# Attention and a top-2 mixture of experts: tiles ordered by rank, rows stored plainly and gathered back

**Profiler page.** The page is one execution under the profiler, slowest core; times in us unless marked ns, Lnnn a source line. Parts: engine busy times, 40 slices in busy tenths (PEclk is TensorE's granted clock), DMA queues, the critical chain, the costliest instruction groups (busy, mean ns, idle before and its releaser), DMA issues. The chain is left out here.

```text
span 703.6 us, 11849 instructions
## 1 busy us (share of the span) xinstructions
PE 548.7 (78%) x2977; PEld 439.0 (62%) x2977; DVE 484.9 (69%) x1523; ACT 261.1 (37%) x502; POOL 454.6 (65%) x346
## 2 busy tenths in 40 slices
PE   3999999999999999630399978869696969888700
PEld 2778777777877777520288766658584858666500
DVE  6676888888788887653199667858595858676600
ACT  3444333333333332220156635426264445445200
POOL 3332576766667777576035678786887776887865
PEclk9998999999899999655599989989898989999855
DMA  7334222222222222113768868878798777876333
GB/s 270 106 89 136 66 83 78 82 77 78 75 73 82 63 66 64 48 59 113 280 199 248 226 136 213 207 148 218 146 241 186 182 182 186 196 185 150 35 26 26
DMA packets 72483, 93.65 MB, mean 133 GB/s; under 512 B 12673, under 2 KB 57729, under 8 KB 67330
## 3 DMA queue, kind: packets, MB, share of 16 engines
q1 hardware_dynamic: 45890, 74.05, 32.2%
q0 software_dynamic: 26560, 19.22, 19.3%
HBM read 25.90 MB, written 26.18 MB: 74 GB/s over the span
## 5 line engine op out<-in xcount | busy, mean ns | idle before, releaser
L726 POOL DMA_INDIRECT out_x<-yo,tok x156 | 252.1, 1616 | 115.4 <-DVE yo L1026 55.0
L677 POOL DMA_INDIRECT rows_in<-yrow,slots x128 | 124.6, 973 | 56.9 <-issue 33.7
L1039 DVE TENSOR_TENSOR hl<-hf,hh 128x512 fp32r<-128x512 f32 x156 | 108.1, 693 | 5.4
L647 ACT ACTIVATE hf<-qp,bst 128x512 f32<-128x512 f32 x104 | 71.7, 689 | 104.6 <-PE qp L401 85.2
L1037 DVE CAST hh<-hf 128x512 fp32r<-128x512 f32 x156 | 69.1, 443 | 13.9 <-ACT hf L647 12.3
L1024 DVE CAST tok<-tok_f 128x4 uint32<-128x4 f32 x39 | 7.6, 194 | 72.4 <-DMA out_x<-yo,tok 72.2
L647 ACT ACTIVATE hf<-kvp,bst 128x512 f32<-128x512 f32 x52 | 35.8, 689 | 44.8 <-PE kvp L401 39.7
L699 POOL TENSOR_TENSOR rs<-ve,half 128x8 f32<-128x8 f32 x20 | 36.1, 1806 | 24.1 <-DVE ve L775 23.1
L399 PE MATMUL qp<-xT_h,wst 128*128 128x512 f32 x104 | 47.3, 454 | 1.5 <-DVE xT_l L1005 1.5
L582 ACT ACTIVATE yrow<-x,nb,rs 128x128 f32<-128x128 f32 x64 | 26.4, 483 | 51.2 <-DVE nb L901 45.2
L394 PE MATMUL rows<-first_sb,xg 128*128 128x128 f32 x156 | 24.2, 279 | 24.6 <-DMA xg<-rows_in 24.6
(11 more groups left out here) (175 smaller groups left out, 1504.8 us busy)
## 6 DMA issues: line engine op xcount, KB each, us to landing
wst<-wres SPq DMA_DIRECT2D x39, 1024.0 KB
xg<-rows_in SPq DMA_DIRECT2D x39, 274.0 KB
xin<-in_x SPq DMA_DIRECT2D x16, 256.0 KB
wraw<-in_w_experts SPq DMA_DIRECT2D x8, 512.0 KB, 4.6
xre<-in_x SPq DMA_DIRECT2D x16, 256.0 KB
out_x<-x SPq DMA_DIRECT2D x16, 256.0 KB
out_x<-yo,tok POOLq DMA_INDIRECT x156
rows_in<-tail SPq DMA_DIRECT2D x9, 274.0 KB, 3.6
```

The costliest lines, as they stand in the source:

```text
L647: nc.scalar.activation(hf[c][:], hbank(t, c)[:], ACT.Silu, bias=bst[t.buf][:, c:c + 1]).then_inc(s["h_silu"], 1)
L677: nc.gpsimd.indirect_dma_start(rows_in, bass.IndirectOffsetOnAxis(ap=slots[o][:, k, j:j + 1], axis=0), rows_of(f, o)[:, j, :], None).then_ ...
L726: nc.gpsimd.indirect_dma_start(out, bass.IndirectOffsetOnAxis(ap=tok[t.buf][:, j:j + 1], axis=0), yo[t.buf][:, j, :], None, compute_op=ALU ...
L1039: nc.vector.tensor_tensor(hl[c][:], hf[c][:], hh[c][:].bitcast(F32), ALU.subtract).then_inc(s["h_low"], 1)
```

**Old kernel.**

| | us |
|---|---|
| median of three runs | 703.59 |
| the profiled execution's own time | 705.48 |
| its span in the profile | 703.6 |
| TensorE matmul busy | 548.7 (78%) |
| VectorE busy | 484.9 (69%) |
| GpSimd busy | 454.6 (65%) |
| ScalarE busy | 261.1 (37%) |

**Computes.**

```python
x = x + attention(layernorm(x))   # 8 heads of 16
x = x + experts(layernorm(x))     # 8 experts, the best 2 of each token

def attention(x):                 # linear attention with rotary q and k
    q, k, v, gate = x @ Wq.T, x @ Wk.T, x @ Wv.T, x @ Wg.T
    num = scale * q @ (k.T @ v) + v.sum()          # per head
    den = scale * q @ k.sum() + 512
    o = num / den + depthwise_conv5(v, lepe_w, lepe_b)
    return (o * gate) @ Wo.T

def experts(x):
    probs = softmax(x @ gate_w.T)
    out = 0
    for e in range(8):            # w1: 128 x 512, w2: 512 x 128
        y = silu(x @ w1[e] + b1[e]) @ w2[e] + b2[e]
        out += y * (probs[..., e] if e is in the token's top 2 else 0)
    return out
```

**Patch.** The expert tiles are ordered by rank first and expert second: the first 512 rows of every expert, then the next 512 of every expert. A tile's weighed rows are no longer accumulated into the output but stored by one plain DMA into `rows_out`, at the place the rows have in the experts' regions (dummy tiles go to a place of their own). For each block of 512 tokens GpSimd waits until the tiles that it needs are stored (counted in groups of three tiles), gathers the two rows of each token by eight indirect DMAs, adds both to the residual and stores the block. The residual stays on chip in `xres` (128 x 64 x 128), x is loaded once, and the residual store and second load are gone. `rows_out` (71,680 rows of 512 bytes) is cleared in 28 pieces, and the loads of experts 2 to 7 are issued between those pieces on the same queue. The weighing moves from VectorE to ScalarE. Rows lose the token number; expert weights and biases share one block. A ring of six buffers holds the rows to scatter. The tile table is made with small matmuls. All loops are unrolled.

```diff
+N_CLEAR = 28
+CLEAR = OUT_ROWS // P * D // N_CLEAR
...
+    rows_out = nc.dram_tensor("rows_out", (OUT_ROWS, D), F32, kind="Internal").ap()
...
@@ sync
-            pipeline(sp, step)
+            def clear(n):
+                sp.dma_start(pieces[:, n * CLEAR:(n + 1) * CLEAR].rearrange("p (n w) -> p n w", w=TSUB * D),
+                             zeros.unsqueeze(1).to_broadcast([P, CLEAR // (TSUB * D), TSUB * D])).then_inc(s["clear_in"], 16)
+
+            for n in range(N_CLEAR):
+                clear(n)
+                if n % 4 == 3 and n // 4 + 2 < E:
+                    load_expert(n // 4 + 2)
...
+            def store_rows(t):
+                r = sp.value_load(tout[0:1, t:t + 1], min_val=0, max_val=DUMP * TS + (NBUF - 1) * TS)
+                after(sp, "yo_ready", t + 1)
+                sp.dma_start(rows_out[bass.ds(r, TS), :].rearrange("(p j) w -> p j w", p=P), yo[t % NBUF][:]
+                             ).then_inc(s[f"stored{t % NBUF}"], 16)
...
@@ scalar
+            for i in range(-LEAD, NB + LAG):
+                step(i, i % 2)
...
+            def weigh(t):
+                after(act, "wv_ready", t + 1)
+                after(act, f"stored{t % NBUF}", t // NBUF * 16, alone=True)
+                after(act, "yo_tr", t + 1)
+                for j in range(TSUB):
+                    last = nc.scalar.activation(yo[t % NBUF][:, j, :], TY[:, j * D:(j + 1) * D], ACT.Copy,
+                                                scale=wv[t % NBUF][:, j:j + 1])
+                last.then_inc(s["yo_ready"], 1)
...
@@ gpsimd
-                for j in range(TSUB):
-                    nc.gpsimd.indirect_dma_start(
-                        out, bass.IndirectOffsetOnAxis(ap=tok[t.buf][:, j:j + 1], axis=0),
-                        yo[t.buf][:, j, :], None, compute_op=ALU.add).then_inc(s[f"summed{t.buf}"], 16)
+            def gather(b):
+                stored = pool.value_load(need_u[b:b + 1, 0:1], min_val=16, max_val=N_GROUPS * 16)
+                for k in range(NBUF):
+                    after_tiles = s[f"stored{k}"]
+                    pool.wait_ge(after_tiles, stored)
+                    pool.nop(nofuse=True)
+                after(pool, "combined", b - 1, alone=True)
+                for k in range(TOP_K):
+                    for j in range(SUB):
+                        nc.gpsimd.indirect_dma_start(
+                            got[b % 2][:, k, j, :], None, rows_out,
+                            bass.IndirectOffsetOnAxis(ap=slots[:, b, k, j:j + 1], axis=0)).then_inc(s[f"got{b % 2}"], 16)
+
+            def combine(b):
+                after(pool, f"got{b % 2}", fills(b, 2) * (TOP_K * SUB * 16), alone=True)
+                nc.gpsimd.tensor_tensor(batch(xres, b), batch(xres, b), got[b % 2][:, 0], ALU.add).then_inc(s["added"], 1)
+                after(pool, "added", b + 1)
+                nc.gpsimd.tensor_tensor(batch(xres, b), batch(xres, b), got[b % 2][:, 1], ALU.add).then_inc(s["combined"], 1)
+                after(pool, "combined", b + 1, alone=True)
+                nc.gpsimd.dma_start(batch(ov, b), batch(xres, b)).then_inc(s["out_in"], 16)
+
+            pool.wait_ge(s["need_ready"], 1)
+            for b in range(NB):
+                if b == NB - 1:
+                    combine(b - 1)
+                gather(b)
+                if 0 < b < NB - 1:
+                    combine(b - 1)
+            combine(NB - 1)
```

More of the change, by code:

```diff
@@ L37 @@
 N_TILES = (TOP_K * N_TOK + E * (TS - 1)) // TS
-W_AT, ID_AT = D, D + E
-ROW = D + E + 1
+ROW = D + E
 WPACK = 2 * F
 BPACK = FC + 1 + E
+WBLOCK = 2 * WPACK + BPACK
 NBUF = 3
+N_GROUPS = N_TILES // NBUF
 DOWN_LAG = 2
-N_COUNT = N_TOK // TS
 LEAD, LAG = 2, 5
-LOOP_FROM, LOOP_TO = 6, 11
-OWN_ROWS = 7
+N_YROW = 6
+ROUNDS = N_TOK // TS
+RE = ROUNDS * E
+REGION = CAP // TS
+DUMP = E * REGION
+OUT_ROWS = (DUMP + 4) * TS
+N_CLEAR = 28
+CLEAR = OUT_ROWS // P * D // N_CLEAR
 N_PROJ = 5
@@ L81, in part @@
             return whole[:, at:at + widths[name]]
+        xres = sb("xres", [P, NB * SUB, D])
+        wres = sb("wres", [P, E, WBLOCK], F32R)
+        first_sb = sb("first_sb", [P, sum(FIRST.values())])
+        table_sb = sb("table_sb", [P, sum(TABLE.values())])
         wproj = part(first_sb, FIRST, "w_proj").rearrange("p (n d) -> p n d", n=N_PROJ)
         idn = part(first_sb, FIRST, "ident")
[L85 to L100, removed]
+        entry_e = part(table_sb, TABLE, "entry_e")
+        entry_from = part(table_sb, TABLE, "entry_from")
+        entry_val = part(table_sb, TABLE, "entry_val")
+        tile_no = part(table_sb, TABLE, "tile_no")
+        group_no = part(table_sb, TABLE, "group_no")
+        dump_row = part(table_sb, TABLE, "dump_row")
         bef16 = sb("bef16", [P, P], BF16)
@@ L137, in build @@
         msum = sb("msum", [P, E])
-        macc = sb("macc", [P, E])
-        macc16 = sb("macc16", [P, E], BF16)
+        cum16 = sb("cum16", [P, NB, E], BF16)
         rk = sb("rk", [P, SUB, E])
         slot_f = sb("slot_f", [P, TOP_K, SUB])
-        slots = [sb(f"slots{i}", [P, TOP_K, SUB], U32) for i in range(2)]
-        cnt = sb("cnt", [1, E])
+        slots = sb("slots", [P, NB, TOP_K, SUB], U32)
+        cum_sel = sb("cum_sel", [P, NB, E])
+        cum = sb("cum", [P, NB])
         fill_at = sb("fill_at", [1, E], U32)
[L147 to L153, removed]
+        val16 = sb("val16", [P, 2], BF16)
+        valid = sb("valid", [P, 1])
+        valid16 = sb("valid16", [P, 1], BF16)
+        pos = sb("pos", [P, 1])
+        pos1 = sb("pos1", [P, 1])
+        pick16 = sb("pick16", [P, N_TILES], BF16)
+        until = sb("until", [P, NB])
         trow_f = sb("trow_f", [1, N_TILES])
-        texp_f = sb("texp_f", [1, N_TILES])
+        tdump = sb("tdump", [1, N_TILES])
         trow = sb("trow", [1, N_TILES], U32)
+        tout = sb("tout", [1, N_TILES], U32)
         texp = sb("texp", [1, N_TILES], U32)
[L158 to L161, removed]
+        need = sb("need", [NB, 1])
+        need_g = sb("need_g", [NB, N_GROUPS])
+        need_s = sb("need_s", [NB, 1])
+        need_u = sb("need_u", [NB, 1], U32)
         attention = ExitStack()
@@ L167, in sa @@
             return attention.enter_context(nc.sbuf_tensor(name, shape, dt))
+        second_sb = sa("second_sb", [P, sum(SECOND.values())])
+        lrows = part(second_sb, SECOND, "lepe_rows").rearrange("p (t d) -> p t d", t=TAPS)
+        cosT = part(second_sb, SECOND, "cos_t")
+        sinT = part(second_sb, SECOND, "sin_t")
+        hmask = part(second_sb, SECOND, "head_mask")
+        wo = part(second_sb, SECOND, "w_o")
+        lb = part(second_sb, SECOND, "lepe_b")
+        gateT = part(second_sb, SECOND, "gate_t")
+        rankw = part(second_sb, SECOND, "rank_w").rearrange("p (j e) -> p j e", j=SUB)
+        reg0 = part(second_sb, SECOND, "region").rearrange("p (j e) -> p j e", j=SUB)
+        bef = part(second_sb, SECOND, "before")
+        wproj_h = sa("wproj_h", [P, N_PROJ, D], F32R)
+        wproj_l = sa("wproj_l", [P, N_PROJ, D], F32R)
+        wconv = sa("wconv", [P, TAPS, D])
+        wconv_h = sa("wconv_h", [P, TAPS, D], F32R)
+        wconv_l = sa("wconv_l", [P, TAPS, D], F32R)
         wraw = [sa(f"wraw{i}", [P, WPACK]) for i in range(2)]
-        xin = [sa(f"xin{i}", [P, SUB, D]) for i in range(2)]
-        xre = [sa(f"xre{i}", [P, SUB, D]) for i in range(2)]
         xn = sa("xn", [P, SUB, D])
@@ L218, in build, with w_part, b_part @@
         yo = [sb(f"yo{i}", [P, TSUB, D]) for i in range(NBUF)]
+        got = [sb(f"got{i}", [P, TOP_K, SUB, D]) for i in range(2)]
+        def w_part(block, n, low):
+            return block[:, low * WPACK + n * P:low * WPACK + (n + 1) * P]
+        def b_part(block, at, n):
+            return block[:, 2 * WPACK + at:2 * WPACK + at + n].bitcast(F32)
         qp = bank("qp", 2)
@@ L249, in hbank, with on @@
         def hbank(t, c):
-            return HB[(t.buf * FC + c) % len(HB)]
+            return HB[(t * FC + c) % len(HB)]
+        def on(i, lag):
+            return 0 <= i - lag < NB
         def has_ln(i):
             return on(i, -2) or on(i, 2)
[L256 to L264, removed]
@@ L294, in build, with real, fills @@
-        xv = x.rearrange("(b j p) d -> p (b j) d", p=P, j=SUB)
[L295 to L301, removed]
+        def all_of(n):
+            return min(n, NB)
+        def real(t):
+            return 0 <= t < N_TILES
+        def fills(n, ring):
+            return n // ring + 1
@@ new lines, in x_arrived, with rows_of, rows_free, batch @@
+        def x_arrived(eng, b):
+            for g, (lo, hi) in enumerate(X_GROUPS):
+                if lo == b:
+                    after(eng, f"x_in{g}", 16, alone=True)
+        def rows_of(b):
+            return yrow[b % N_YROW]
+        def rows_free(eng, b):
+            after(eng, f"scat{b % N_YROW}", b // N_YROW * (SUB * TOP_K * 16), alone=True)
+        xv = x.rearrange("(b j p) d -> p (b j) d", p=P, j=SUB)
+        ov = out.rearrange("(b j p) d -> p (b j) d", p=P, j=SUB)
```

(147 more changed lines are left out.)

371 lines of the change are left out of this document (137 added, 234 removed).

**Outcome.** New time over old: 1.0718, so slower.

The changed kernel takes 755.51 us, the median of ten runs (753.22 to 759.64), against 705.09 us before in ten runs: 1.0718 times, with a 95% interval of 1.068 to 1.0756. The change makes the kernel 50 us slower. The profiled execution took 754.71 us; its span is 752.9 us.

What follows compares the result with a forecast made beforehand. It took TensorE to bound the attention stage and GpSimd the expert stage before the change; first expert tile at 400 us plus 316 us gave 716 us. It predicted 714 us, range 680 to 750 us.

Steps and rivals of the forecast that it cites:

- The step on that stall: Attention stage: the last weights wait behind the clears until 125 us; ScalarE and TensorE stand still, 55 us lost.
- the price of an expert tile: Expert stage: with the accumulation gone, a tile should take 6.8 us, against 8.3 us for the later tiles before.
- the sum: Whole kernel: first expert tile at 400 us plus an expert stage of 316 us (35 x 6.8 + 73 + 5).
- The work that GpSimd is left with at the end: End of expert stage: the last five blocks need tile 33 or later; 73 us of GpSimd work starts only there.
- The strongest way to a faster kernel: Clears over 410 GB/s or stall partly absorbed, tiles 6.45 us: 35 us lost, 680 us; faster by over 1% given 0.27.
- The worry that ScalarE would be nearly full: Expert stage: ScalarE gains four scalings of about 0.48 us per tile and is nearly full.

**Why the prediction was right in its direction and wrong in its size.**

The main cause of the slowdown is where the expert weights stand in their queue. The loads of experts 2 to 7 were issued between 28 clears of 1.3 MB on the same queue; the last weights could be split only at 112.4 us instead of 69.5, ScalarE takes its work in order, and TensorE, held up behind it, was busy for only 13.6 to 24.4 us out of each 30. With those loads alone moved ahead of the clears the first expert tile started at 341.1 us instead of 380.8, and the kernel took 716.2 us, 1.009 times the kernel before (709.4 us beside these runs) instead of 1.072: 7 us of the 50 were left. The Trainium skill's page "DMA: Bandwidth & Descriptors" (section "Queues, rings and completion order") states the ground for it: on each DMA engine the descriptors of one issuing queue are consumed in ring order. The trace agrees: a load of 0.5 MB took 12.9 us (median) to land instead of 4.6. The larger part of the delay came ahead of that, since the last load was issued only at 99.5 us instead of 53.5; issuing one clear alone took SyncE 3.05 us (median).

The step on that stall was right in kind and too large in size. It took 350 GB/s from stores of rows and expected the last weights at 125 us and 55 us of loss. The DMA engines moved 409 GB/s while the clears ran, the last split began 43 us late, and the first expert tile came 36.2 us late.

The step that failed is the price of an expert tile: "A tile should then take 6.8 us". Undisturbed tiles do take 6.45 us, but 12 of 38 took 8.9 to 18.3 us and the mean was 8.1. Up to the store of the 33rd tile, for which the last five blocks of gathers wait, the expert stage took 283 us where the sum had 35 x 6.8 = 238. The prediction asked whether GpSimd's time was short enough to stay under TensorE's, and did not ask what a burst of its gathers does to the other engines. The runs show that beside eight or more gathers in a row TensorE's signals come late, and that ScalarE, and the others behind it, then stand still for mostly 2 to 12 us at a time. From the kernel with the weights moved ahead, the same gathers and additions were reordered so that mostly four gathers followed each other. The first tile and the last then lay 274.6 us apart instead of 312.2, and the kernel took 684.5 us instead of 716.2, 3.4% less than the kernel before.

So the expert stage took 372 us instead of the 316 predicted. Against the sum of 716 us the stall ahead of it was 19 us shorter, the tiles took 45 us more and the rest behind the 33rd tile 11 us more: 753 us, above the range. That the direction was right is owed to the stall, which was foreseen; that the miss was not larger is luck, since the stall's excess hid part of it.

The work that GpSimd is left with at the end was foreseen: five blocks of 14.5 us were predicted, and from one block's first gather to the next one's it took 14.6 to 14.8 us, and 18.5 us to the last. With the last block's landing, additions and store, 89 us passed from the storing of the tile they waited for (664.2 us) to the end, where the sum had 78. This tail is why taking the accumulating scatters away gave so little even with most of the stalls gone: in the reordered kernel TensorE was done at 631 us instead of 666 in the kernel before, 35 us earlier, but the kernel took only 26 us less (684.5 us against 710.3).

The strongest way to a faster kernel asked for clears above 410 GB/s and tiles at 6.45 us. The first nearly came true (36 us lost, as that way had it), the second did not, and so its 680 us were out of reach. The worry that ScalarE would be nearly full fell too: the four scalings took 0.37 us each and not 0.48, and from 420 to 460 us, before the first gathers, it was busy for 30 of 40 us while TensorE had no hole.

What stays open is how a run of gathers makes TensorE's signals late, and why up to 20 accumulating scatters in a row in the kernel before, 1.9 us apart where the gathers were 1.25, did not. The trace shows when the signals come, not what holds them. Since the ends of matmuls are modelled, it does not prove either that the products themselves were in time. That five signals came within 0.24 us, for products whose modelled ends lie 8 us apart, suggests that the products were done and only the signals were held.

**What to carry to other kernels.**

Before bulk traffic goes on a queue, write down what must still come through it and when an in-order engine needs it: here the same bytes in another order were worth some 40 us. A modelled end is not an arrival: where an engine stands still although its input looks finished, see when the signal came. A cheap operation on a side engine has a price in bursts too, so look at what the other engines do while eight of them follow each other, and break the run with work that has to be done anyway rather than with a wait. Ordering tiles so that results are ready early helps only as far as the engine that collects them keeps up: the last group still waits for the last tiles.

**What the runs showed of the hardware.**

Beside sixteen gathers in a row TensorE's signals came up to 12.6 us after the modelled end of their products, and ScalarE stood still for 3.97 and then 11.99 us; VectorE's and ScalarE's own signals were not late in that stage. Beside runs of four, with the same bytes in all, TensorE's signals were under 2 us late, and beside up to 20 accumulating scatters in a row, 1.9 us apart, in time. A pause for the landing of four gathers cost 2.6 to 6.6 us of GpSimd's time beside the tiles' transfers. While 36.7 MB of zeros were written from on-chip memory, the DMA engines were full and moved 409 GB/s, above the 350 GB/s estimated from row stores. A VectorE cast of 0.43 us took up to 2.1 us beside a GpSimd addition.
